# Down weights requested earlier, their low parts on GpSimd, the low parts of gated tiles on VectorE

**Profile.** The page is one execution under the profiler, slowest core; times in us unless marked ns, Lnnn a source line. Parts: engine busy times, 40 slices in busy tenths (PEclk is TensorE's granted clock), DMA queues, the critical chain, the costliest instruction groups (busy, mean ns, idle before and its releaser), DMA issues.

```text
span 83.8 us, 1076 instructions; the slowest of 8 cores (78.4 to 84.1 us)
## 1 busy us (share of the span) xinstructions
PE 70.4 (84%) x331; PEld 50.1 (60%) x331; DVE 58.2 (69%) x139; ACT 43.0 (51%) x58; POOL 42.3 (50%) x58
## 2 busy tenths in 40 slices
PE   6989896999999998469996019999999999879930
PEld 2256652889888867236573017778888887548520
DVE  1174878420689991079999999439959999998070
ACT  4145547680699893991989000395699940000000
POOL 6331499969500204990044925972591596670000
PEclk9999999999999999999999975569999999999998
DMA  0979999997039999991067760708566584960003
GB/s 1 249 169 261 310 314 255 241 219 233 8 81 249 241 235 390 409 416 45 8 233 272 280 221 0 254 0 295 219 237 227 207 317 155 356 241 0 0 0 125
DMA packets 5765, 16.69 MB, mean 199 GB/s; under 512 B 896, under 2 KB 1408, under 8 KB 5760
## 3 DMA queue, kind: packets, MB, share of 16 engines
q0 software_dynamic: 3312, 10.88, 39.0%
q1 hardware_dynamic: 2304, 5.49, 23.7%
q10 hardware_dynamic: 144, 0.26, 0.9%
HBM read 7.19 MB, written 0.26 MB: 89 GB/s over the span
## 4 chain that ended last, share of the span: by engine, by line
PE 45%; DVE 30%; issue 8%; ACT 8%; POOLq 3%; POOL 3%; DVEq 0%; ACTq 0%
PE banks L903 7%; PE banks L896 5%; PE banks L897 5%; DVE own L645 5%; PE banks L770 5%; DVE g_lo L653 5%; PE banks L868 4%; PE banks L869 4%; ACT own L526 3%; POOLq L141 3%; DVE own L643 3%; PE banks L874 3%; PE banks L887 2%; DVE dn_lo L362 2%; POOL g_hi L439 2%
## 5 line engine op out<-in xcount | busy, mean ns | idle before, releaser
L868 PE MATMUL banks<-x_hi,up_hi 128*128 128x512 f32 x34 | 15.0, 441 | 0.1
L903 PE MATMUL banks<-g_lo,dn_hi 128*128 128x512 f32 x26 | 9.8, 461 | 5.0 <-DVE g_lo L653 4.4
L869 PE MATMUL banks<-x_hi,up_lo 128*128 128x512 f32 x34 | 13.8, 405 | 0.0
L874 PE MATMUL banks<-x_lo,up_hi 128*128 128x512 f32 x34 | 13.5, 410 | 0.0
L896 PE MATMUL banks<-g_hi,dn_hi 128*128 128x512 f32 x28 | 11.6, 413 | 0.6 <-DMA g_hi<-own 0.6
L897 PE MATMUL banks<-g_hi,dn_lo 128*128 128x512 f32 x28 | 11.4, 408 | 0.0
L350 POOL TENSOR_TENSOR up_lo<-up_raw,up_hi 128x512 fp32r<-128x512 f32 (+1 forms) x8 | 10.7, 1354 | 0.0
L522 ACT ACTIVATE own<-banks 128x1024 f32<-128x1024 f32 x10 | 9.9, 1023 | 1.2 <-PE banks L874 1.1
L526 ACT ACTIVATE own<-own 128x1024 f32<-128x1024 f32 x10 | 10.2, 1054 | 0.0
L903 PEld LDWEIGHTS banks<-g_lo,dn_hi 128*128 128x128 f32 x26 | 5.1, 209 | 7.9 <-DVE g_lo L653 5.3
L645 DVE TENSOR_TENSOR own<-own,banks 128x1024 f32<-128x1024 f32 x8 | 9.6, 1206 | 0.0
(11 more groups left out here) (162 smaller groups left out, 127.7 us busy)
## 6 DMA issues: line engine op xcount, KB each, us to landing
g_hi<-own POOLq DMA_DIRECT2D x7, 512.0 KB, 3.1
g_hi<-up_raw POOLq DMA_DIRECT2D x4, 512.0 KB, 2.9
up_raw<-in_up SPq DMA_DIRECT2D x3, 512.0 KB, 7.9
g_hi<-dn_raw POOLq DMA_DIRECT2D x3, 512.0 KB, 3.0
up_hi<-in_up POOLq DMA_DIRECT2D x5, 256.0 KB, 5.4
dn_raw<-in_dn SPq DMA_DIRECT2D x2, 640.0 KB, 6.8
dn_hi<-dn_raw POOLq DMA_DIRECT2D x2, 640.0 KB, 6.8
up_raw<-in_up SPq DMA_DIRECT2D x1, 640.0 KB, 10.1
```

Source lines behind the costliest of these rows:

```text
L868: pe.matmul(h, up_hi[:, i, :], x_hi[:], start=True, stop=False)
L869: pe.matmul(h, up_lo[:, i, :], x_hi[:], start=False, stop=False)
L874: ins = pe.matmul(h, up_hi[:, i, :], x_lo[:], start=False, stop=True)
L903: ins = pe.matmul(o_ps, dn_hi[:, i - SPLIT.start, :], g_lo[j % NG_T][:, k, :], start=False, stop=(j == LAST_LOW - 1 and k == PAIR - 1))
```

**Starting point.**

| what | before |
|---|---|
| time, median of 3 | 85.5 us (85.45 to 86.11) |
| profiled execution's own time | 86.91 us |
| its span, slowest core (5) | 84.1 us |
| spans of the 8 cores | 78.4 (core 4) to 84.1 us |
| mean granted TensorE clock by core | 0.946 to 0.979 |
| busy in the page's core: TensorE / VectorE / ScalarE / GpSimd | 70.4 / 58.2 / 43.0 / 42.3 us |
| VectorE, multiplication by routing weights, whole tile | 1206 and 1217 ns each |
| VectorE, low part of a gated tile, mean of 5 | 1762 ns |
| idle of TensorE waiting for VectorE's low parts | 4.4 us |

**Reference program.**

```python
x = x + tanh(g_xattn) * cross_attention(layernorm(x), ctx)      # 16 equal heads of 8
xf = layernorm(x)                                               # 4096 tokens x 128
# router: 64 experts in 8 groups, best 4 groups, best 8 experts; weights from sigmoid scores
combine = scatter(top-8 weights * 2.5)                          # tokens x 64
for each expert e:                                              # hidden size 64 each
    acc += combine[:, e] * (relu(xf @ up_w[e]) ** 2 @ down_w[e])
shared = relu(xf @ shared_up_w) ** 2 @ shared_down_w            # hidden size 256
out = x + tanh(g_ffn) * (acc + shared)
```

**Modification.** The sync engine requests the down weights once up piece 2's cast has landed, where it waited for the last piece's, and in a new order: first chunk, the unsplit units, the other chunks, then the transposed input. All low parts of down weights are made by GpSimd, three of them directly behind the routing and the last up pieces and ahead of the first `high`, the other four one by one between later `high`s (before, four were VectorE's). All low parts of gated tiles are VectorE's (before, tiles 4, 7, 10 and 13 were GpSimd's). ScalarE squares some tiles one step earlier.

```diff
-SQUARES_BY = {2: 1, 5: 2, 8: 3, 9: 5, 10: 7, 12: 8, 13: 10, 14: 11, 15: 13, 16: NPAIR}
+SQUARES_BY = {2: 1, 5: 2, 7: 3, 8: 4, 9: 6, 10: 8, 12: 9, 13: 11, 14: 12, 15: 14, 16: NPAIR}
...
-LO_DVE = (2, 3, 5, 6, 8, 9, 11, 12, 14, 15)
-DN_DVE = 4
+LO_POOL = ()
+DN_FIRST = 3
+DN_AFTER = 2
...
-            if j in LO_DVE:
-                eng.wait_ge(s_lo_dve, count(LO_DVE, j))
+            if j in LO_POOL:
+                eng.wait_ge(s_lo_pool, count(LO_POOL, j))
             else:
-                eng.wait_ge(s_lo_pool, count(LO_DVE, j, False))
+                eng.wait_ge(s_lo_dve, count(LO_POOL, j, False))
...
-            sp.wait_ge(s_hicast[-1], 16)
-            for c, units in enumerate(DN_CHUNKS):
+            sp.wait_ge(s_hicast[DN_AFTER], 16)
+            sp.dma_start(dn_raw[:, DN_CHUNKS[0], :], dn[:, DN_CHUNKS[0], :]).then_inc(l_dn[0], 16)
+            for units in DN_FULL:
+                sp.dma_start(dn_raw[:, units, :], dn[:, units, :]).then_inc(l_dnfull, 16)
+            for c, units in enumerate(DN_CHUNKS[1:], 1):
                 sp.dma_start(dn_raw[:, units, :], dn[:, units, :]).then_inc(l_dn[c], 16)
             sp.wait_ge(s_xTp, 1)
             sp.wait_ge(s_stats, NT)
             sp.dma_start(y, xT_in).then_inc(l_xT, 16)
-            for units in DN_FULL:
-                sp.dma_start(dn_raw[:, units, :], dn[:, units, :]).then_inc(l_dnfull, 16)
...
                 up_low(pool, p)
-            late = list(range(DN_DVE, len(DN_PIECES)))
+            for p in range(DN_FIRST):
+                dn_low(pool, p)
+            late = list(range(DN_FIRST, len(DN_PIECES)))
             for j in range(FULL_FIRST, FULL_FIRST + HI_AHEAD):
                 high(j)
...
-                if j not in LO_DVE:
+                if j in LO_POOL:
                     high_part(pool, j)
...
             def low(j):
-                if j not in LO_DVE or j in FULL:
+                if j in LO_POOL or j in FULL:
                     return
...
             gated(0)
-            dn_low(dve, 0)
 
             dve.wait_ge(s_wrtp, 1)
             for j in range(SHARED, NPAIR + G_LEAD):
                 if j < NPAIR:
                     gated(j)
-                if j < DN_DVE:
-                    dn_low(dve, j)
                 if SHARED <= j - G_LEAD:
                     low(j - G_LEAD)
```

**Predicted.** VectorE was taken as the limit once GpSimd's chain lets the first low part start near 41.8 us: from 43.0, 27.4 us of operations, 1.5 of collisions, 6.5 of tail and 1.4 to reported time give 79.8 us, range 77.3 to 82.8.

**Effect.** New time over old: 0.9379, so faster.

The changed kernel takes 80.34 us (median of 4 runs, 80.05 to 81.07) against 85.81 us for the kernel before on the same chip (85.45 to 87.22): a ratio of 0.9379, 95% interval 0.9256 to 0.9501. The forecast was 79.8 us. The profiled execution took 81.07 us, its slowest core's span is 77.7 us, and the eight cores lie between 76.5 and 77.7 us (78.4 to 84.1 before), with a mean granted TensorE clock of 0.994 to 1.000.

A forecast was written before the change was run, and what follows sets the result against it.

The forecast's parts named there:

- a chain over GpSimd: Before tile 1's low part: three up pieces to 34.9 us, three down pieces to 38.7, first rounding 3.1 us, until near 41.8.
- The forecast of the start: First low part of a gated tile on VectorE: starts near 41.8 us, against 46.5 before.
- the mis-sized term of the sum: VectorE's low parts of gated tiles: four GpSimd down pieces still collide with them, adding 1.5 us.
- The sum: VectorE from 43.0 us: 11 gatings and 13 low parts, about 1.14 us each, 27.4 us, to 70.4; 71.9 with collisions.
- The tail: Behind the last low part: 6.5 us, mostly products that wait for nothing new, unchanged, giving a span of 78.4 us.
- The step from span to time: From the slowest core's span to reported time: 1.4 us, taking 78.4 us to about 79.8.
- The way to a slower kernel: Before 35 us: down transfers crowd out up pieces' rounding, TensorE starves and falls to the lower clock, about 87 us; slower 0.04.

**Why the prediction was right, and which terms were off.**

**The main cause.** The kernel became faster, 80.34 us from 85.81, because VectorE finishes the first low part of a gated tile (a subtraction, high part from original) at 44.05 us instead of 50.49 on the slowest core; the span shrank by the same 6.4 us, from 84.1 to 77.7. Of the 6.4 us, 3.7 are an earlier start (46.54 to 42.82), and 2.7 a shorter operation (3.95 to 1.23 us). Behind that instant VectorE works its list without a wait, and the program needs a constant time: 33.56 to 33.75 us on all eight cores of the changed kernel and of three variants that also have every low part of a gated tile on VectorE, while the instant itself lay between 42.9 and 48.1 us.

That the kernel before also needed 33.6 us behind that instant is chance. Its VectorE had 20 operations left there instead of 24, which is 4.5 us less work at 1.13 us each, but it waited 3.2 us for ScalarE and lost 1.05 us to a second collision. Its lines, core 5, timelines of TensorE, ScalarE and VectorE:

```profile
50.55 1.22 PE L903 MATMUL banks<-g_lo,dn_hi 128*128 128x512 f32 x2 [4.04 <-DVE g_lo L653]
...
54.36 1.02 ACT L522 ACTIVATE dn_raw<-banks 128x1024 f32<-128x1024 f32 x1 [7.82 <-PE banks L874]
...
56.44 1.22 DVE L645 TENSOR_TENSOR up_raw<-up_raw,banks 128x1024 f32<-128x1024 f32 x1 [2.54 <-ACT up_raw L526]
...
62.87 1.22 DVE L645 TENSOR_TENSOR up_raw<-up_raw,banks 128x1024 f32<-128x1024 f32 x1 [0.68 <-ACT up_raw L526]
...
74.21 2.27 DVE L653 TENSOR_TENSOR g_lo<-dn_raw,g_hi 128x1024 fp32r<-128x1024 f32 x1
```

TensorE stood still for VectorE's long low part, ScalarE for TensorE, and then VectorE for ScalarE. VectorE waits for nobody in this stretch of the changed kernel, nor with the old order of squares put back alone.

**The earlier start comes mostly from the early request of the down weights.** The prediction said that down weights, requested some 6 us sooner, would no longer hold VectorE up, and that a chain over GpSimd would set the new start. That was right. Tile 1 was gated (multiplied by the routing weights) at 33.05 us (forecast 32.7, before 39.0), and the first low part started at 42.82 (forecast 41.8). With the late request put back alone the kernel took 83.2 us, 2.9 more, and its first low part started at 44.99: of the 3.7 us, this run gives 2.2 to the request, which leaves 1.5 for the rest, with the down pieces off VectorE's list. With the early request alone, on the kernel before, it took 83.1 us against 86.05. The request also makes the cores alike, and the time is that of the slowest: the first low part started between 41.6 and 42.8 us on the eight cores of the changed kernel, between 42.8 and 45.0 with the late request, and between 41.8 and 46.5 in the kernel before. The forecast of the start missed by 1 us on the slowest core. It let GpSimd start its three up pieces at 30.6 us, when the routing is done; there the routing was done at 31.0, and GpSimd first issued the rounding of the last chunk of down weights and started at 31.58. On five of the eight cores it did wait for the routing, as forecast. The last chunk gained less than the first: on the slowest cores the first was requested 7.4 us sooner, the last only 3.8 us (20.26 against 24.04), because it now stands behind the unsplit units in the queue, and its rounding was issued 2.6 us sooner (31.04 against 33.68).

**The shorter operation comes from taking the collision apart.** In the kernel before, VectorE's first low part, from 46.54 to 50.49 us, coincides with two subtractions of GpSimd and ends 1.1 us behind the second. GpSimd's timeline, core 5:

```profile
46.33 1.27 POOL L362 TENSOR_TENSOR dn_lo<-dn_raw,dn_hi 128x512 fp32r<-128x512 f32 x1
47.54 0.57 POOL L439 DMA_DIRECT2D g_hi<-own  x1
48.13 1.27 POOL L362 TENSOR_TENSOR dn_lo<-dn_raw,dn_hi 128x512 fp32r<-128x512 f32 x1
```

The prediction saw the collision but expected VectorE to keep paying, and added 1.5 us for the four down pieces that follow. It paid nothing: every low part of a gated tile in the changed kernel took 1.21 to 1.23 us, on all cores, and one GpSimd subtraction was the one stretched, to 2.14 us from about 1.3 on the slowest core. This is the mis-sized term of the sum. With four down pieces back on VectorE the operation took 3.98 us again and ended at 45.93. With all down pieces given to GpSimd and nothing else changed, on the kernel before, it took 1.23 us on three cores and 1.44 to 2.81 on five, and the kernel 82.9 us in the median. The Trainium skill, "SBUF — State Buffer", section "Who interferes with whom", says that a VectorE instruction with two SBUF inputs contends with a GpSimd instruction that reads SBUF, and that the issue order decides which blocks; the stretching on either side agrees, with 3.95 us in one kernel and GpSimd's 2.14 us in the other. ScalarE's new order of squares, which the prediction did not weigh, belongs to this: with the old order put back the first low part took 2.80 to 2.92 us on seven of eight cores, and the two runs with agreeing cores 81.4 us, about 1.0 more. The ratios, 0.9423 and 0.9379, do not separate the two, so this 1.0 us rests on the trace.

**The rate behind it was right.** The sum had 11 gatings and 13 low parts at 1.14 us each, 27.4 us; from 44.05 the last low part ended at 71.25, 27.2 us later. The tail was taken as 6.5 us and was 6.45. The sum counted the four low parts that moved from GpSimd to VectorE as part of this list, and left open whether they were worth moving. They were not: with these four back on GpSimd the kernel took 78.85 us, ratio 0.9115 against 0.9379, with intervals that do not touch. That part of the change gave back some 2 us of the gain (1.5 by the medians); the time behind the first low part was 31.6 to 32.9 us over its eight cores instead of 33.6.

**Three errors met, and that the miss is only 0.5 us is partly luck.** The first low part was put 1.05 us too early (end at 43.0 instead of 44.05), the collisions were put at 1.5 us and cost nothing, and the list was put 0.2 us too long, so the span was forecast at 78.4 us and was 77.7. The step from span to time was put at 1.4 us, the median of the runs less the span of a different execution. Like with like, the profiled execution before took 86.91 us at a span of 84.1, so 2.8 us; after the change it was 81.07 at 77.7, so 3.4, and 2.7 or 2.8 in the other three executions. From the span of 77.7 to the median of 80.34 it is 2.6, 1.2 more than was put. The 0.7 us too much in the span and the 1.2 us too little in the step leave the 0.5.

**The way to a slower kernel did not open.** The down transfers were to crowd out the last up weights, and TensorE to starve and fall to the lower level of its clock. From 30 to 35 us it was busy 4.64 of 5 us. From 60 to 70 us it was busy 3.8 of every 5 us, in short waits for VectorE, and the granted clock stayed at 1.00, that is 2.4 GHz. In the kernel before it had stood still for 4.04 us (the 4.4 us that the prediction gave this wait include a second, shorter one), and the granted clock was 0.50, 1.2 GHz, from 50 to 55 us. The columns are the stretch, its length, busy us and count of TensorE's matmuls, its weight loads, VectorE, ScalarE and GpSimd, granted clock, DMA share, GB/s; core 5:

```profile
50.00:55.00 5.00, 4.45 (x11) 3.49 (x12) 3.89 (x4) 0.64 (x1) 3.06 (x3) 0.50 0.31 110
```

**What to carry to other kernels.**

When an engine's list runs without a wait to the end, find the instant from which that is so and forecast that instant; what lies behind it is the count of operations times their rate, plus the tail. Do not read it off the old trace as one number: here the old and the new stretch agree at 33.6 us only because four added operations and the waits and the collision that went away cancel. Look at what the other engine does just before and during a critical subtraction: one that lasts three times its normal length is waiting out work elsewhere, and reordering can move the cost to the side with slack. A bundle that wins as a whole can hold a part that loses, so price the work handed to the engine that sets the pace.

**What the runs showed of the hardware.**

- A colliding subtraction of VectorE can wait through more than one of GpSimd's. Before, its 3.95 us reach from 46.54 to 50.49; GpSimd's subtractions ran from 46.33 to 47.60 and from 48.13 to 49.40, and VectorE did not get its turn in the 0.5 us between, filled by the issue of a casting transfer.
- The recorded starts do not tell who gives way. In the changed kernel, on core 0, the first low part is recorded at 41.67, 0.17 us behind the start of a GpSimd transfer issue, and took 1.23 us. With the old squares, also on core 0, it is recorded at 42.29, 0.18 us behind such an issue, and took 2.80 us. GpSimd's next subtraction is recorded 0.42 and 0.41 us later; it took 1.95 us in the first case and 1.29 in the second. What decides was not settled.
- Gatings of a whole tile, whose weight comes from PSUM, took 1.20 to 1.23 us on every core of every profile, whatever GpSimd did beside them.
- A request can keep the sync engine's queue much longer on one core than on the others. Two requests of down weights took 3.36 us on the changed kernel's core 7, where the last chunk's rounding was also the latest of all cores, and 1.35 to 2.17 us on its other seven. In the kernel before, three such requests took 1.27 or 1.28 us on all eight cores. What holds the queue is open.
